# A kernel of two residual layers, 8 cores: where the first half of image 1's normalised planes is stored

## The edit

In image 1 the four stores of the first half of the planes are issued by SyncE in image 0's loop of additions, behind the addition with k == 19 and behind the fetch for k == 23. The four stores of the second half stay where all eight were, at the start of image 1. What a store moves, and what it waits for, is as before.

```diff
+HALF_STORE_AT = 19
...
+            def store_half(i, hh):
+
+                for par in range(2):
+                    sp.wait_ge(lo0_ready[par], i * 16 + (hh + 1) * 8)
+                    apart(sp)
+                for t in range(CT):
+                    sp.dma_start(bass.AP(ND, t * P * NROW + hh * NROW // 2, [[NROW, P], [1, NROW // 2]]),
+                                 bass.AP(N, t * NROW + hh * NROW // 2, [[CT * NROW, P], [1, NROW // 2]])
+                                 ).then_inc(nd_stored, 16)
+
             def image(i, more):
...
                 else:
-                    for hh in range(2):
-                        for par in range(2):
-                            sp.wait_ge(lo0_ready[par], i * 16 + (hh + 1) * 8)
-                            apart(sp)
-                        for t in range(CT):
-                            sp.dma_start(bass.AP(ND, t * P * NROW + hh * NROW // 2, [[NROW, P], [1, NROW // 2]]),
-                                         bass.AP(N, t * NROW + hh * NROW // 2, [[CT * NROW, P], [1, NROW // 2]])
-                                         ).then_inc(nd_stored, 16)
+                    store_half(i, 1)
...
                         if k + IN_RING < OUTS:
                             fetch(i, k + IN_RING)
+                        if k == HALF_STORE_AT:
+                            store_half(i + 1, 0)
```

## What the kernel has to compute

```python
def _L0_conv_ref(x, K_w, K_b, conv0_w, conv0_b, ln_w, ln_b, conv1_w, conv1_b):
    query = x.reshape(b, c, hw)
    key = jnp.einsum('bchw,oc->bohw', x, K_w) + K_b[None, :, None, None]
    key = jax.nn.softmax(key.reshape(b, kk, hw).transpose(0, 2, 1), axis=1)
    filters = jnp.einsum('bcn,bnk->bck', query, key).reshape(b, c, k, k)
    filters = jnp.einsum('bcij,oc->boij', filters, conv0_w) + conv0_b[None, :, None, None]
    ...   # layer norm of the filters, relu
    filters = jnp.einsum('bcij,oc->boij', filters, conv1_w) + conv1_b[None, :, None, None]
    out = jax.lax.conv_general_dilated(x.reshape(1, b * c, h, w), filters.reshape(b * c, 1, k, k), ...,
                                       feature_group_count=b * c)
    return out.reshape(b, c, h, w)

def _L1_conv_ref(x, WA, bA, WB, bB, WV, bV, WR, bR):
    A = jnp.einsum('mc,bcn->bmn', WA, xf) + bA[None, :, None]
    Bm = jax.nn.softmax(jnp.einsum('mc,bcn->bmn', WB, xf) + bB[None, :, None], axis=1)
    Vm = jax.nn.softmax(jnp.einsum('mc,bcn->bmn', WV, xf) + bV[None, :, None], axis=1)
    Z = jnp.einsum('bmk,bkn->bmn', jnp.einsum('bmn,bkn->bmk', A, Bm), Vm)
    return (jnp.einsum('cm,bmn->bcn', WR, Z) + bR[None, :, None]).reshape(b, c, h, w)

x = x + _L0_conv_ref(_gn(x), ...)   # x: (16, 512, 64, 64) f32; _gn: group norm, 32 groups
x = x + _L1_conv_ref(_gn(x), ...)
```

## Baseline

| | |
|---|---|
| time, median of 2 runs | 764.18 us (761.87 to 766.48) |
| the profiled execution: its time | 762.67 us |
| its span, core 1 (all cores 752.4 to 760.9) | 760.9 us |
| TensorE busy | 596.9 us, 78% |
| VectorE busy | 548.8 us, 72% |
| ScalarE, GpSimd busy | 396.0 and 238.7 us |
| DMA, mean over the span | 188 GB/s |
| the issue group of the planes' stores, image 0 | x4, 2304 KB each |
| the same, image 1 | x8, 1152 KB each |

### Profiler output for the unedited kernel

How to read it: one execution, slowest core, us unless ns; L and a number is a source line. 1 busy time by engine, 2 the same in 40 slices (tenths; PEclk the granted TensorE clock), 3 DMA queues, 4 the chain that set the end, 5 groups by cost and what they waited for, 6 DMA issues and landing times.

```text
span 760.9 us, 19416 instructions; the slowest of 8 cores (752.4 to 760.9 us)
## 1 busy us (share of the span) xinstructions
PE 596.9 (78%) x7832; PEld 498.0 (65%) x7832; DVE 548.8 (72%) x1118; ACT 396.0 (52%) x877; POOL 238.7 (31%) x234
## 2 busy tenths in 40 slices
PE   0243782799988998999777495499979989799895
PEld 0233682799988975666343395499979988476641
DVE  5775765598988864998677875478768895584496
ACT  0777674133464747956756466033445564795500
POOL 3786241000142543523757301000132452352200
PEclk9998796799999999999989787699999999999998
DMA  9843897679995750590599997799998755000038
GB/s 271 312 191 160 258 238 195 171 191 223 264 212 141 176 139 29 194 306 1 147 247 278 302 353 200 205 282 229 280 259 193 164 127 134 19 1 2 1 154 288
DMA packets 146474, 143.37 MB, mean 188 GB/s; under 512 B 41808, under 2 KB 128336, under 8 KB 141136
## 3 DMA queue, kind: packets, MB, share of 16 engines
q1 hardware_dynamic: 103888, 110.41, 50.1%
q10 hardware_dynamic: 42496, 31.71, 17.2%
HBM read 81.27 MB, written 60.82 MB: 187 GB/s over the span
## 4 chain that ended last, share of the span: by engine, by line
PE 52%; DVE 24%; DMA 9%; ACT 7%; SPq 3%; issue 3%; ACTq 0%; DVEq 0%; POOL 0%; POOLq 0%
PE bank L1791 25%; PE bank L1811 15%; DMA TW<-convolved 4%; DVE TW L1482 4%; DVE N L1601 4%; PE bank L1711 3%; DVE VB L1482 3%; DVE N L1254 3%; DMA RAW<-filters 2%; PE bank L1731 2%; SPq L610 2%; PE bank L1800 2%; DMA X<-x 2%; DVE RAW L1594 2%; ACT TW L889 1%
## 5 line engine op out<-in xcount | busy, mean ns | idle before, releaser
L1791 PE MATMUL bank<-X,TW 128*128 128x120 f16 (+1 forms) x2016 | 125.4, 226 | 30.4 <-DVE TW L1482 28.6
L1791 PEld LDWEIGHTS bank<-X,TW 128*128 128x128 f16 x2016 | 121.3, 102 | 31.8 <-issue 31.8
L1811 PE MATMUL bank<-N 128*128 128x384 f16 x768 | 140.0, 329 | 0.0
L1791 PE MATMUL bank<-X,VB 128*128 128x120 f16 (+1 forms) x2016 | 118.8, 220 | 2.7 <-DVE VB L1482 1.9
L1791 PEld LDWEIGHTS bank<-X,VB 128*128 128x128 f16 x2016 | 114.8, 98 | 3.2 <-issue 3.2
L1811 PEld LDWEIGHTS bank<-N 128*128 128x128 f16 x768 | 75.8, 99 | 43.6 <-issue 1.5
L752 POOL TENSOR_SCALAR N<-X,NRM 128x512 f32<-128x512 f32 x32 | 31.5, 989 | 189.3 <-DMA X<-convolved 164.6
L889 ACT ACTIVATE N<-X,NRM 128x512 f16<-128x512 f32 (+1 forms) x80 | 62.9, 807 | 48.5 <-DMA convolved<-N 18.3
L1047 ACT ACTIVATE YS<-bank,VB 128x128 f32<-128x128 f32 x128 | 48.1, 455 | 76.7 <-PE bank L1791 71.2
L1482 DVE COPY TW<-RAW 32x1536 f16<-32x1536 f16 x88 | 55.4, 629 | 37.0 <-DMA RAW<-filters 21.4
L1891 PE MATMUL bank<-VB,XS 128*128 128x512 f32 x128 | 62.9, 629 | 16.7 <-DVE RAW L1594 14.7
(11 more groups left out here) (196 smaller groups left out, 1119.0 us busy)
## 6 DMA issues: line engine op xcount, KB each, us to landing
X<-x SPq DMA_DIRECT2D x16, 1024.0 KB, 15.9
X<-convolved ACTq DMA_DIRECT2D x56, 256.0 KB, 6.6
X<-normalized SPq DMA_DIRECT2D x6, 2016.0 KB, 20.8
RAW<-filters SPq DMA_DIRECT2D x160, 60.0 KB, 4.6
normalized<-N SPq DMA_DIRECT2D x4, 2304.0 KB, 9.1
normalized<-N SPq DMA_DIRECT2D x8, 1152.0 KB, 15.7
convolved<-YS ACTq DMA_DIRECT2D x32, 256.0 KB, 4.7
convolved<-N ACTq DMA_DIRECT2D x32, 256.0 KB, 4.8
```

The costliest lines, as they stand in the source:

```text
L1791: mm = pe.matmul(o, lhs, rhs, start=(n == 0 and wl == 0 and xl == 0), stop=(n == len(blocks) - 1 and wl == 1))
L1811: mm = pe.matmul(o, pixels(1, t, nt, lo), wt[:, t, :], start=(fresh and t == tiles[0] and lo == 0 and wt is W1h), stop=(last and t == tile ...
```

## A guess before measuring

The prediction took the DMA engines as the limit in image 0's additions, whose later end delays logits, softmax and filters. It summed 764.2 + 12.5 = 776.7 us and predicted 776.5 us, range 765 to 783.

## Measured

Run time went up by 1.3%.

The changed kernel takes 777.25 us (median of 11 runs; 766.33 for the kernel before, 10 runs). The ratio is 1.0131, with a 95% interval of 1.0099 to 1.0162: about 10 us slower. Medians over all runs contain some disturbed ones; the ratio leaves them out.

What follows compares the result with a forecast made beforehand.

Steps and rivals of the forecast that it cites:

- the additions are bound by DMA: Image 0's output additions: DMA engines busy 0.99 of the time; one addition takes about 1.9 us, VectorE needs 1.1.
- The term for the additions: Image 0's additions: four stores take 14 to 15 us, 2 us off for VectorE catching up, ending 12 to 13 later.
- only fetches issued after the stores are delayed: Image 0's additions: fetches for the twenty-fifth addition and later are issued behind the four stores, 4.7 MB.
- they share one queue with the stores: Image 0's additions: the four moved stores share the fetches' queue, with later fetches issued behind them.
- the place of the rows' fetches would hardly change: Image 1's rows: ready about as before or a little earlier; the fetch waiting for the stores was at 458.2 us.
- That gives nothing back: Transposes and filters behind the additions: the filters' store, 18 us behind the rows' fetches, landed in 3.3 us; no gain.
- the landing of the filters' store: After the additions: the filters' store, issued at 476.1 us, landed in 3.3 us.
- TensorE's granted clock: Behind the additions: TensorE's granted clock, 0.72 there, taken as unchanged.
- The rival, that small fetches leave room for large stores: Image 0's additions: fetches at 269 GB/s nearly hide the stores, rows come earlier, about 763 us; no separate chance given.

## Review

### Why the prediction was right

The change issues the first four of eight stores of image 1's planes, 4.7 MB, among the last third of image 0's additions instead of behind them. The main cause of the outcome: it put these bytes into a stage in which the DMA engines are the limit and each addition waits for a fetch, and took them from one in which almost nothing waits for them. With the same four stores cut to 64 KB each the kernel took 1.0013 times the kernel before, and with them issued behind the 28th addition, when no fetch follows, 0.9979 times; with them among the fetches it took 1.0131 times, and the additions grew from 58.2 to 71.6 us.

- The forecast was 776.5 us, from a sum of 764.2 for the kernel before and 12.5 for the change; measured were 777.25 us against 766.33, and by the ratio about 10 more. The outcome, within 2% and on the slow side, was the one expected. That forecast and measured time lie within 1 us of each other is partly luck: the kernel before came out 2 us above the number used, and the change 2 us below.
- That the additions are bound by DMA was right. In the kernel before the engines are busy for 0.99 of the time there, and the chain of waits runs through the fetches.
- The term for the additions was right within a microsecond: 14 to 15 us for the four stores less 2 for catching up, so 12 to 13; the additions grew by 13.4 us. At the 323 GB/s of the stretch 4.7 MB take 14.6.
- That only fetches issued after the stores are delayed was right: behind the last fetch the stores left the additions at 57.1 us. That this is so because they share one queue with the stores was wrong, though its number held. With the stores in ScalarE's queue the additions took 71.5 us and the kernel 775.64 us, as slow as from SyncE's queue, and with one store behind each of four additions they took 69.8 us and 776.02 us. In all three ways that were tried, putting these bytes ahead of needed fetches costs about their time on the DMA engines.
- That the place of the rows' fetches would hardly change was right: the fetches of image 1's rows, which wait for all planes, were issued at 457.2 us (median over the cores) both before and after, though the additions ended about 14 us later.
- "That gives nothing back" was the term that was off. From the first transpose to the first pack of image 1 the profiled execution needs 55.1 instead of 58.5 us, which I had put at no change. The forecast took the landing of the filters' store, 3.3 us, from core 1 alone. Over the eight cores of the kernel before it took 3.09 to 7.42 us, median 5.2, issued 13 to 18 us behind the rows' fetches; in the changed kernel it is issued 27 to 28 us behind them and takes 3.1 us on every core. That it is slowed by the rows' fetches still under way fits this but was not tested by itself. On four cores of the kernel before a small VectorE operation also takes 2.2 to 2.5 us too long beside a memset of GpSimd (below), and on none of the changed kernel. Without these two parts the stretch is 52.4 us before and 52.0 after. I had also taken TensorE's granted clock as unchanged; on core 1 the mean over the transposes was 0.83 (428 to 461 us) before and 0.87 (438 to 469 us) after, both mixtures of the levels 1.2 and 2.4 GHz, and 0.4 us are left for this and everything else. With the stores cut to 64 KB the stretch is also shorter (55.8 us) and the timed ratio does not fall, so how much of the 3.4 us reaches the time of the slowest core stays open.
- The rival, that small fetches leave room for large stores, holds in part only: the stretch moves 323 GB/s instead of 269. That extra, 54 GB/s over 22 us, is 1.2 MB of the 4.7. For the rest the fetches had to wait.

### What to carry to other kernels

Before a transfer is moved to an earlier place, read the DMA share of the stretch that it moves into and whether the chain of waits runs through DMA there. Here, at a share of 0.99 and with a chain of fetches, the stores cost about their bytes over the rate (4.7 MB, 12 to 13 us in the additions) whether they came in one piece, in four, or from another engine's queue. A store that nobody waits for belongs behind the last fetch that somebody waits for. And read a landing time on all cores before it enters a sum: the filters' store took 3.3 us on one core and up to 7.4 on others of the same execution.

### What the runs showed of the hardware that was not expected

In the kernel before, a VectorE tensor_scalar of 49x49 f32 took 0.24 us on some cores and 2.5 to 2.8 us on others of the same execution. Each slow one ends within 0.1 us of GpSimd's memset of RAW. From the timelines of the kernel before, GpSimd and VectorE on core 1:

```profile
431.37 2.66 POOL L830 MEMSET RAW<- 128x3072 f32 x1 [8.09 <-DMA out<-RAW]
```

```profile
431.50 2.57 DVE L1369 TENSOR_SCALAR DG<-ID,MC 49x49 f32<-49x49 f32 x1
```

The memset ends at 431.37 + 2.66 = 434.03, the tensor_scalar at 434.07. On core 0, where the memset starts at 428.1 us, it starts at 426.8 and takes its 0.24:

```profile
L1369 DVE TENSOR_SCALAR DG<-ID,MC x1: 241/241/241, 426.8 to 426.8; 49x49 f32<-49x49 f32 x1
```

On all four fast cores it had ended 0.2 to 1.0 us before the memset started. It was met on 4 of 8 cores before, on 3 of 8 with the stores cut to 64 KB (2.3 to 2.7 us there), on 1 of 8 with one store behind each of four additions, and on none of the changed kernel, with the stores in ScalarE's queue or with them behind the 28th addition. The memset waits for the output's stores and so moves with them. The Trainium skill, "SBUF — State Buffer", section "Who interferes with whom", has a rule that fits: the two engines share a pair of ports that one of them holds for a whole instruction, and a tensor_scalar of VectorE can be in a mode that needs it. No run here tried the operation in another mode or the memset on another engine.
